# Values of three groups in steps of six units, and a third bank of scores

### What does this kernel compute?

```python
# first block (L0): x = x + gate * routed experts, from nx, evidence = softmax(q k^T) v, and the condition
# second block (L1), x_kv is ctx of 1500 rows, x_q has 56 rows for each of 16 batches
xq = _ada_ln(x_q, t_vec, Wss_q, bss_q)
xkv = _ada_ln(x_kv, t_vec, Wss_kv, bss_kv)
q = (xq @ Wq + bq).reshape(B, Lq, nh, dh)              # nh = 16 heads of dh = 8
kv = (xkv @ Wkv + bkv).reshape(B, Lkv, 2, nh, dh)
k, v = kv[:, :, 0], kv[:, :, 1]
scores = jnp.einsum('bqhd,bkhd->bhqk', q, k) / jnp.sqrt(jnp.float32(dh))
attn = jax.nn.softmax(scores, axis=-1)
out = jnp.einsum('bhqk,bkhd->bqhd', attn, v).reshape(B, Lq, H)
return x_q + (out @ Wp + bp)
```

### What was edited?

A step of values covers the units whose products are issued together; `VALUES_AFTER` and `VALUES_LAST` say after which unit of its group a step is issued. For the first three groups there are now two steps of six units, after units 10 and 16, instead of three of four units after 9, 13 and 16. The last group keeps its steps. From unit 21 on, scores rotate over three banks (7, 2, 4) instead of two (4, 7), until unit 40, where four are used as before in another order. Bank 2 is taken from the maxima, which rotate over banks 5 and 6 from maximum 30 on (issued ahead of unit 20) and over three banks before that. The first use of a new bank of scores waits for the last maximum in that bank and no longer for all 48. The copies of the last four tiles of values of batch 1 on ScalarE stand behind units 9, 13, 15 and 17 instead of 6, 7, 8 and 9.

```diff
@@ -57,16 +57,17 @@
 SETS = [(g, HW * (g % 2) + 2 * k, 2, KT * g + k * HU) for g in range(HALVED) for k in range(2)]
 SETS += [(g, HW * (g % 2), HW, KT * g) for g in range(HALVED, GROUPS)]
 
-STEPS = [tuple(KT * g + h * HU + 2 * i + k for h in range(2) for k in range(2)) for g in range(GROUPS) for i in range(HU // 2)]
-STEPS[-1:] = [(UNITS - HU - 2 + k, UNITS - 2 + k) for k in range(2)]
+STEPS = [tuple(KT * g + h * HU + 3 * i + k for h in range(2) for k in range(3)) for g in range(GROUPS - 1) for i in range(2)]
+STEPS += [tuple(UNITS - KT + h * HU + 2 * i + k for h in range(2) for k in range(2)) for i in range(2)]
+STEPS += [(UNITS - HU - 2 + k, UNITS - 2 + k) for k in range(2)]
 FIRST = 2 * NC + 2
 LEAD = 2
 EXTRA = 2
-FREE_BANKS = UNITS - 8
-VALUES_AFTER = (9, 13, 16)
+RING_OF_TWO, THREE_SCORES, FREE_BANKS = 30, 21, UNITS - 8
+VALUES_AFTER = (10, 16)
 VALUES_LAST = (9, 11, 12, 13)
 SUM_AFTER, Y_AFTER, COPY_AT = (7, 7, 8, 7), (12, 12, 10, 12), 5
-VALUES_COPY = range(6, 6 + TPC)
+VALUES_COPY = 9, 13, 15, 17
 TAIL = 14
 HV = NF * H + E
 
@@ -117,7 +118,7 @@
 
 def maxima_bank(n):
 
-    return (5, 6, 2)[n % 3]
+    return (5, 6, 2)[n % 3] if n < RING_OF_TWO else (5, 6)[n % 2]
 
 
 def maxima_at(n):
@@ -130,10 +131,10 @@
 def values_at(n):
 
     def place(k):
-        g, i = divmod(k, HU // 2)
-        if k < (GROUPS - 1) * HU // 2:
+        g, i = divmod(k, 2)
+        if g < GROUPS - 1:
             return KT * g + VALUES_AFTER[i]
-        return UNITS - KT + VALUES_LAST[k - (GROUPS - 1) * HU // 2]
+        return UNITS - KT + VALUES_LAST[k - 2 * (GROUPS - 1)]
     return [k for k in range(len(STEPS)) if place(k) == n]
 
 
@@ -232,7 +233,9 @@
         accO = bank[0], bank[3]
 
         def score_bank(n):
-            return (bank[4], bank[7], bank[2], bank[6])[n % 4 if n >= FREE_BANKS else n % 2]
+            if n < THREE_SCORES:
+                return (bank[4], bank[7])[n % 2]
+            return (bank[2], bank[4], bank[6], bank[7])[n % 4] if n >= FREE_BANKS else (bank[7], bank[2], bank[4])[n % 3]
 
         turn_full = [sem(f"turn_full{n}") for n in range(2 + len(APART))]
         turn_free = [sem(f"turn_free{n}") for n in range(2 + len(APART))]
@@ -683,7 +686,7 @@
                 if before:
                     pe.wait_ge(sem("exp_done"), before[-1] + 1)
                 elif n >= 2:
-                    pe.wait_ge(sem("a_free"), MAXIMA)
+                    pe.wait_ge(sem("a_free"), 1 + max(m for m in range(MAXIMA) if bank[maxima_bank(m)] is score_bank(n)))
                 if n < 2:
                     pe.wait_ge(sem(f"qblk_ready{2 + n}"), 1)
                 for t, w, j in products:
@@ -925,7 +928,7 @@
                         act.wait_ge(sem("pv_done"), step_of(n - NPROB) + 1)
                     run(prob[n % NPROB], score_bank(n)[0:KP, 0:HW * W2], ACT.Exp).then_inc(sem("exp_done"), 1)
                 if n in VALUES_COPY:
-                    copy_values(1, 2, [n - VALUES_COPY[0]])
+                    copy_values(1, 2, [VALUES_COPY.index(n)])
                 for name, k in beside(n):
                     if name == "m":
                         copy_maxima(k)
```

### What did one profiled run look like?

One profiled execution on the slowest core, in us unless ns is written; L12 is line 12 of the kernel. 1 busy time (PEld: TensorE's weight loads), 2 busy tenths in 40 slices (PEclk: granted clock), 3 DMA queues, 4 the chain that ended last, 5 costly groups with the idle time before them and its releaser, 6 DMA issues.

```text
span 95.8 us, 2649 instructions; the slowest of 8 cores (93.9 to 95.8 us)
## 1 busy us (share of the span) xinstructions
PE 87.0 (91%) x1001; PEld 61.7 (64%) x1001; DVE 67.4 (70%) x204; ACT 58.0 (61%) x143; POOL 16.7 (17%) x49
## 2 busy tenths in 40 slices
PE   5998997999998998999998999999999999899940
PEld 1575543989786775967844457566766685677840
DVE  1426984789852898998979999977997799503030
ACT  5044624474014756769999889867775786587400
POOL 7400000000192110000495711040101010100000
PEclk9999999999999999999999999999999999999999
DMA  1899992074992067679939399800000000000000
GB/s 31 163 249 276 236 307 116 7 143 117 258 337 75 21 238 218 153 189 219 199 79 207 94 241 206 212 11 3 0 7 0 7 0 0 9 10 3 7 0 12
DMA packets 4697, 11.17 MB, mean 117 GB/s; under 512 B 1065, under 2 KB 1321, under 8 KB 4684
## 3 DMA queue, kind: packets, MB, share of 16 engines
q1 hardware_dynamic: 4684, 10.99, 44.2%
HBM read 6.31 MB, written 0.07 MB: 67 GB/s over the span
## 4 chain that ended last, share of the span: by engine, by line
PE 59%; DMA 18%; SPq 7%; DVE 6%; issue 4%; ACT 4%; POOL 0%; DVEq 0%; ACTq 0%
PE bank L712 11%; PE bank L655 9%; PE bank L690 9%; DMA pd<-D 8%; DMA rB<-r_scr 8%; SPq L273 7%; PE bank L480 5%; PE bank L472 5%; DVE mx L1185 3%; DMA r_scr<-rT 3%; PE bank L723 2%; PE bank L733 2%; PE bank L511 2%; PE bank L437 2%; PE bank L583 2%
## 5 line engine op out<-in xcount | busy, mean ns | idle before, releaser
L1185 DVE TENSOR_REDUCE mx<-bank 112x1 f32<-112x500 f32 x48 | 29.7, 671 | 3.4 <-PE bank L655 3.3
L655 PE MATMUL bank<-kst,qblk 98*128 98x500 bf16 x48 | 17.5, 377 | 0.3 <-DVE mx L1185 0.2
L690 PE MATMUL bank<-qblk,kst 98*128 98x112 bf16 x192 | 16.8, 213 | 1.1 <-ACT P0T L926 0.4
L690 PEld LDWEIGHTS bank<-qblk,kst 98*128 98x128 bf16 x192 | 12.5, 98 | 8.1 <-ACT qblk L780 2.0
L926 ACT ACTIVATE ctxT<-bank 125x448 f32<-125x448 f32 x18 | 9.1, 551 | 3.4 <-PE bank L690 3.2
L437 PE MATMUL bank<-warm 128*128 128x512 bf16 x22 | 8.6, 483 | 1.2 <-DVE warm L1000 1.2
L712 PE MATMUL bank<-ctxT,vs 125*32 125x112 f32 x144 | 8.5, 262 | 0.0
L829 ACT ACTIVATE vs<-bank,rstd 125x128 f32<-125x128 f32 x24 | 7.0, 378 | 1.3 <-PE bank L480 1.3
L655 PEld LDWEIGHTS bank<-kst,qblk 98*128 98x128 bf16 x48 | 4.8, 102 | 4.5 <-issue 2.1
L926 ACT ACTIVATE pd<-bank 125x448 f32<-125x448 f32 x12 | 6.2, 546 | 2.4 <-PE bank L690 2.3
L1207 DVE RECIPROCAL rsum<-bank 128x56 f32<-128x56 f32 x4 | 2.0, 504 | 6.9 <-PE bank L723 6.9
(11 more groups left out here) (207 smaller groups left out, 176.0 us busy)
## 6 DMA issues: line engine op xcount, KB each, us to landing
kst<-kpc SPq DMA_DIRECT2D x24, 187.5 KB, 3.5
rB<-r_scr SPq DMA_DIRECT2D x2, 750.0 KB, 5.7
ctxn<-ctx SPq DMA_DIRECT2D x6, 224.0 KB
pd<-D SPq DMA_DIRECT2D x1, 513.5 KB, 5.2
pe<-E SPq DMA_DIRECT2D x1, 512.0 KB, 8.2
pd<-D SPq DMA_DIRECT2D x1, 449.5 KB, 7.4
pf<-F SPq DMA_DIRECT2D x1, 449.5 KB, 8.7
pc<-C SPq DMA_DIRECT2D x1, 448.0 KB, 8.0
```

The source lines that it names most:

```text
L655: mm(bank[maxima_bank(n)][:, 0:CH], qblk[:, b, w, :], kst[b][:, w, c * CH:(c + 1) * CH], start=True, stop=True).then_inc(sem("a_full"), 1)
L690: last = mm(score_bank(n)[:, j * W2:(j + 1) * W2], kst[b][:, w, t * KP:t * KP + KW], qblk[:, b, w, 0:W2], start=True, stop=True)
L1185: v.tensor_reduce(mx[:, n // NC, n % NC:n % NC + 1], bank[maxima_bank(n)][0:W2, 0:CH], AX.X, ALU.max).then_inc(sem("a_free"), 1)
```

### How long did it take before?

| what | before |
|---|---|
| time, median of 3 runs | 97.81 us (97.79 to 98.1) |
| time of the profiled execution | 97.66 us |
| its span on the slowest core | 95.8 us |
| TensorE matmuls (PE) busy | 87.0 us, 91% |
| VectorE (DVE) busy | 67.4 us, 70% |
| ScalarE (ACT) busy | 58.0 us, 61% |
| maxima, L655, 48 products | 17.5 us busy, 0.3 us idle before them |
| scores, L690, 192 products | 16.8 us busy, 1.1 us idle before them |
| reductions of maxima, L1185, 48 | 29.7 us busy, 3.4 us idle before them |

### What did the forecast say?

The prediction took TensorE to set the pace in the loop. From 97.81 us it took off 1.25 us (steps 0.45, covered wait 0.6, third bank of scores 0.2) and added 0.25 us for VectorE: 96.8 us, range 95.9 to 97.8 us.

### Faster or slower?

New time over old: 1.0117, so slower.

| what | before | after |
|---|---|---|
| time, median | 97.93 us (14 runs) | 99.16 us (14 runs) |
| ratio to before, 95% interval | | 1.0117 (1.0092 to 1.0141) |
| profiled execution's own time | 97.66 us | 98.77 us |
| its span on the slowest core | 95.8 us | 97.0 us |
| VectorE idle ahead of reductions, 52 us to the end of the loop | 2.8 us | 4.0 us |

The kernel is slower by 1.2%, about 1.15 us (97.93 x 0.0117). The ratios leave out slow runs, which the medians include, so the two differ a little.

The account below looks back on a forecast made before the run.

Parts of the forecast that it names:

- TensorE sets the pace: In the loop over 48 units, TensorE is the limiting engine, busy 4.88 and 4.81 us in two stretches of 4.90 us.
- Each step less saves about 0.15 us, three save 0.45.: First three groups, six steps of values instead of nine: 0.11 us plus a little start saved per step, 0.45 us together.
- A longer step behind unit 10 covers the wait for the copy of maxima, 0.6 us.: After unit 10, a step between the maxima copy and waiting scores hides 0.6 of 0.8 us idle (58 to 84 us).
- A third bank of scores removes 0.2 us.: Scores in the loop: the third bank should remove most of one further short wait for an exponential, 0.2 us.
- VectorE stands idle for about 0.5 us in each of some three steps, its slack pays for most of that; I charge 0.25 us.: Steps from maximum 30 on: two banks leave VectorE idle; its 1.37 us slack in 9.80 us covers most, 0.25 us charged.
- the buffer: Maxima banks, taken as full before each step: at 0.671 us per reduction, three hold 2.0 us and two 1.34 us.
- The way to the other side: Units 21 to 37: TensorE waits 0.1 us nearly each, 1.7 us, giving 98.3 us; chance 0.13 for slower by over 0.3%.

### Why was the prediction wrong?

The forecast was 96.8 us, 1% faster; the kernel took 1.2% more time than before (99.16 against 97.93 us). **The main cause, about 0.8 of 1.15 us: from maximum 30 on VectorE has two banks of maxima in place of three, while TensorE's steps of values have grown from 0.90 to 1.2-1.3 us.** Behind the step at unit 28 VectorE then stood idle for 1.16 us, and afterwards TensorE waited for VectorE's reductions. With three banks and the same long steps that idle time was 0.53 us and the loss 0.37% (0.03 to 0.72) instead of 1.17%; with two banks, a third bank of scores and the old short steps the loss was 0.09% (-0.18 to 0.37). The rest, about 0.36 us, came with the long steps and the moved copies of values, from which the forecast had expected a gain.

- *"TensorE sets the pace", so that fewer steps (0.45 us) and a covered wait (0.6 us) give 1.05 us.* **This is the step that failed by most.** With steps and copies as changed and the banks as before, the kernel took 0.37% more time, about 0.36 us: 1.4 us away from the forecast. The premise was true of the kernel before. With all its reductions halved in length it took the same time (ratio 0.9985, 0.9941 to 1.0029), though seven cores then waited 0.4 to 0.7 us for keys and may have lost a gain there. It was not true of the kernel with long steps. In the loop VectorE had none of the chain before; it had 3.0 us with long steps and three banks, and 8.4 us after the whole change. The next points take the two gains one by one.
- *"Each step less saves about 0.15 us, three save 0.45."* Over the two groups from unit 16 to unit 40 TensorE's busy time fell by 0.15 us for two steps less, some 0.08 us each (0.16 us with the banks put back). The steps' own pieces on the chain from unit 16 to unit 28 fell by 0.20 us for one step less, from 0.90 + 0.90 + 0.82 to 1.22 + 1.20 us. So a saving is there, but the products around the steps, which count longer behind a wait (a maxima product 0.39 us, without a wait 0.21), took a part of it back. Even with the banks put back, the middle of the loop (the end of the step at unit 16 to that at unit 28) got only 0.08 us shorter.
- *"A longer step behind unit 10 covers the wait for the copy of maxima, 0.6 us."* It does: the waits of TensorE's weight loads for that copy, 1.2 us in three places of the loop before, are gone from the list of after. But the weight loads of the transpositions ahead, which feed that copy, now wait 1.3 us for GpSimd, where they waited 0.3 us. Here are the three waits, the first two of before and the last of after (us in total, times, longest us):

```profile
PEld bank L690 <- ACT qblk L780: 1.2, 3, 0.4
PEld bank L666 <- POOL nm_parts L391: 0.3, 1, 0.3
PEld bank L669 <- POOL nm_parts L394: 1.3, 3, 0.5
```

  And the transposition that now stands ahead of the first long step (the line below, TensorE's timeline of after) had to wait 0.41 us for VectorE, which had queued the release of its bank behind its reductions. In the old order the step behind unit 9 had run in that time. One wait was exchanged for another, and up to the end of the step behind unit 16 the changed kernel was 0.3 us behind, not ahead. With the banks put back it was 0.3 us behind there as well, so this part belongs to the steps and copies. Moving the four copies of values back gave 0.2 us of it in the trace.

```profile
60.09 0.26 PE L669 MATMUL bank<-identB,nm_parts 112*2 112x112 bf16 x2 [0.41 <-DVE yc L1239]
```

- *"A third bank of scores removes 0.2 us."* Not seen behind long steps. With it taken away and the rest left, the time was 1.3% above before (1.0080 to 1.0183), which can't be told from the change's 1.2%; the stage from unit 16 to unit 28 took 10.37 us in both. Behind the old short steps, the new banks made the trace 0.15 us longer from unit 16 to unit 28 and 0.22 us shorter after that, so a gain may have been there; the third bank was not tried by itself.
- *"VectorE stands idle for about 0.5 us in each of some three steps, its slack pays for most of that; I charge 0.25 us."* **This step failed too.** The idle times were 0.50, 1.16 and 0.61 us, against 0.50, 0.53 and 0.61 us with three banks: two of the three pauses cost nothing extra, and the one behind unit 28 doubled. Taking the third bank of maxima from the kernel with long steps cost 1.17 - 0.37 = 0.80%, or 0.8 us: three times the charge. The traces agree: from one set of maxima ahead of the loop to the start of the last step, the loop took 33.97 us before, 35.01 us after, 34.29 us with the long steps alone and 33.88 us with the new banks alone. So the two together cost 1.04 - 0.32 + 0.09 = 0.81 us more than they cost apart. The slack that was to pay, VectorE's 1.37 us of idle time in two windows of before, did not lie free: 1.26 us of it (0.22, 0.41 and 0.63 us) were pauses in which VectorE waited for the next maxima product. An engine can't work ahead into such a pause, as the pause is there because it has nothing to work on.
- Put right one at a time, the two failed steps weigh differently. With the charge at 0.8 us the forecast is still faster than before (97.81 - 1.25 + 0.8 = 97.4 us). With the gain of 1.05 us replaced by the measured loss it is slower (97.81 + 0.36 - 0.2 + 0.25 = 98.2 us). The sign turns on the first step; the size needs both.
- The prediction also priced the buffer too high. It took 0.671 us for a reduction, which is the mean length of one; back to back they overlap in the records, one following another by 0.59 us (three took 1.84 us). And it took the ring as full when a step begins. It is not: at 75.42 us, when the step behind unit 28 began, VectorE had 0.40 us of reductions left, since TensorE had itself just waited for the bank. With three banks it had 1.02 us left at the same point (step at 74.87, end at 75.89 us).
- The way to the other side that the prediction named (TensorE waits for VectorE and ScalarE at nearly every unit from 21 to 37, 98.3 us) had the direction and the ring of two right, with too small a chance. Its price was not: TensorE waited for reductions five times, 1.1 us in all, and the time was 0.9 us above that forecast, which had kept the full saving of 1.25 us.

A bank could not be shared to get round this. The Trainium skill, "PSUM — Partial Sum Buffer", sections "Terms" and "Specifications (TRN2)", says that one matmul's output fits in one bank, 512 values of fp32 per partition. That agrees with the rows: a maxima product writes 500 columns, and each occupies a bank alone. The third bank of scores was taken from the maxima; whether another bank could have been freed was not tried.

### What carries over to other kernels?

Before making one engine's uninterrupted stretch longer, ask for each engine that it feeds: how much work is left in that engine's buffers when the stretch begins, and is it longer than the stretch? Here 0.40 us of reductions was left, and the next product came 1.5 us after the step had begun; and the answer must be taken from the trace, not from banks times duration. Two changes that each cost little can cost much together, when one drains a buffer and the other makes it smaller, so they are to be timed apart and together. A gain worked out for the engine that sets the pace holds only as long as the change leaves it in that place: here 1.05 us was expected, and 0.36 us was lost. A slack read as busy time against the window is worth nothing if it lies in pauses that the feeding engine makes.

### What did the runs show of the hardware?

- With reductions over 250 of 500 columns in the changed kernel, TensorE waited 2.7 us for keys on core 4 (0.00 us busy in 62 to 64 us), and the granted clock fell to 0.50, the level of 1.2 GHz. It was 0.50 from 64 to 70 us, in which TensorE was busy for 5.95 us, and 0.97 in 70 to 72 us. By the Trainium skill, "TensorE: Matmul & The Clock Gate", "Part 1: The HAM clock gate", an idle array is passed at 1.2 GHz and activity releases it to 2.4 GHz; the rows agree. The length of the wait alone doesn't tell which core falls: core 1 with 1.6 us kept 1.00, and core 5 with 1.6 us and core 6 with 1.5 us fell to about 0.50. A shortened stage can thus lose more by arriving early at a wait than it gained: the span was 98.6 us on core 4 and 95.1 us on core 1.
- The mean clock of a core lay under 0.985 in 22% of the core spans of before and 27% of those of after (of 168 and 88 spans). Where the traces of after show it, the clock fell to 0.50 at about 21 us while TensorE was busy throughout, as windows of core 3 of after show:

```profile
19.00:21.00 2.00, 2.00 (x17) 2.00 (x18) 1.54 (x6) 1.18 (x4) 0.00 (x0) 0.93 0.56 103
21.00:23.00 2.00, 2.00 (x9) 1.69 (x7) 1.89 (x9) 0.60 (x2) 0.00 (x0) 0.50 1.00 349
23.00:25.00 2.00, 2.00 (x27) 1.93 (x28) 1.76 (x11) 0.38 (x1) 0.00 (x0) 0.71 1.07 307
```

  It is not the cause of the difference: on cores with a mean clock of 0.99 or more the median span was 96.0 us after (45 spans) and 95.2 us before (114 spans), and on those under 0.985 it was 97.05 and 96.2 us. This 0.8 us is less than the 1.15 us of the times; where the rest lies was not found. What makes the clock fall there was not settled.
